# Filler products on TensorE placed elsewhere: ten ahead of the first turns, seven around them, fifteen in the attention chain

### What is the reference?

```python
mod = (_silu(L0_c) @ L0_wmod).reshape(L0_c.shape[0], 6, 1, -1)
sa, ca, ga, sb, cb, gb = (mod[:, 0], mod[:, 1], mod[:, 2], mod[:, 3], mod[:, 4], mod[:, 5])
ga = (2 * (ga >= 0) - 1) * jnp.maximum(jnp.abs(ga), 0.25)
gb = (2 * (gb >= 0) - 1) * jnp.maximum(jnp.abs(gb), 0.25)
h = _layernorm(x, axis=-1) * (1 + ca) + sa
x = x + ga * _L0_attn_ref(h, ...)       # q, k, v, g projections, rope, elu + 1,
                                        # S += k^T v, Z += sum k over chunks of 64,
                                        # g * (q S) / (q Z), then @ Wo.T + bo
h = _layernorm(x, axis=-1) * (1 + cb) + sb
x = x + gb * _L0_ffn_ref(h, ...)        # silu(h up) * (h gate), then down; ternary weights
```

### What was edited?

`keep_busy(6)` and the unused `fill` go. A filler product is now one that goes to the last 128 columns of bank 2, which no other step writes while fillers run; the first one waits for the constants, those of the attention chain wait for semaphores (`pre_masked`, `o_copied`) that earlier steps of PE's program have waited for or caused. Ten stand ahead of `turn_rows(0)`, two behind each of the first two turns, three behind the third, five ahead of `turn_output(0, 0)`, six between `turn_norm(0, 0)` and `turn_norm(0, 1)`, and two behind each of `project_output(1, 0)` and `project_output(1, 1)`: 32 in all. The order of all else stays.

```diff
--- before.py
+++ after.py
@@ -1001,16 +1001,28 @@
 
         @block.tensor
         def _(pe):
-            def keep_busy(products, b=2):
+            def fill(start=False):
+
+                nc.tensor.matmul(bank[2][:, 3 * P:4 * P], mean_mat[:], mean_mat[:], start=start, stop=True, skip_group_check=True)
+
+            def fill_first():
 
                 pe.wait_ge(const_made, 3)
-                for _ in range(products):
-                    nc.tensor.matmul(bank[b][:, 0:P], mean_mat[:], mean_mat[:], start=True, stop=True)
-
-            def fill():
-
-                pe.wait_ge(rope_multiplied, len(UNITS))
-                keep_busy(1, unit_bank[1])
+                fill(start=True)
+
+            def fill_open():
+
+                fill()
+
+            def fill_masked():
+
+                pe.wait_ge(pre_masked, 1)
+                fill()
+
+            def fill_copied():
+
+                pe.wait_ge(o_copied, TILES)
+                fill()
 
             def mod_columns():
 
@@ -1263,10 +1275,26 @@
                         last.then_inc(y2_made, 1)
 
 
+            fill_first()
+            fill_open()
+            fill_open()
+            fill_open()
+            fill_open()
+            fill_open()
+            fill_open()
+            fill_open()
+            fill_open()
+            fill_open()
             turn_rows(0)
+            fill_open()
+            fill_open()
             turn_rows(1)
-            keep_busy(6)
+            fill_open()
+            fill_open()
             turn_rows(2)
+            fill_open()
+            fill_open()
+            fill_open()
             project_unit(0, "k")
             project_unit(1, "k")
             project_half("v", 0)
@@ -1304,6 +1332,11 @@
             numerator_states(0)
             numerator(0)
             project_half("v", 7)
+            fill_masked()
+            fill_masked()
+            fill_masked()
+            fill_masked()
+            fill_masked()
             turn_output(0, 0)
             turn_output(0, 1)
             sum_kv(1)
@@ -1314,11 +1347,21 @@
             numerator_states(1)
             numerator(1)
             turn_norm(0, 0)
+            fill_copied()
+            fill_copied()
+            fill_copied()
+            fill_copied()
+            fill_copied()
+            fill_copied()
             turn_norm(0, 1)
             turn_output(1, 0)
             turn_output(1, 1)
             project_output(1, 0)
+            fill_copied()
+            fill_copied()
             project_output(1, 1)
+            fill_copied()
+            fill_copied()
             up_gate(0, 0)
             up_gate(0, 1)
             turn_norm(1, 0)
```

### What did one profiled run look like?

One profiled execution on the slowest core, in us unless ns is written; L12 is line 12 of the kernel. 1 busy time (PEld: TensorE's weight loads), 2 busy tenths in 40 slices (PEclk: granted clock), 3 DMA queues, 4 the chain that ended last, 5 costly groups with the idle time before them and its releaser, 6 DMA issues.

```text
span 97.5 us, 2273 instructions; the slowest of 8 cores (96.3 to 97.5 us)
## 1 busy us (share of the span) xinstructions
PE 80.6 (83%) x866; PEld 68.6 (70%) x866; DVE 74.2 (76%) x170; ACT 62.6 (64%) x111; POOL 56.3 (58%) x68
## 2 busy tenths in 40 slices
PE   0000599999999999999999996991899999999970
PEld 0000397898886789999878884880678988888850
DVE  0449888999999098999828999999977769554551
ACT  5044599929999999999989159040642866766000
POOL 7145525659699745769975890687003400999310
PEclk9999999999999999999999999999759999999998
DMA  2799999999999000000000000000000000000032
GB/s 29 184 202 272 315 293 364 341 274 334 353 353 310 29 7 0 0 0 0 7 0 0 3 7 0 0 7 0 0 0 0 10 0 0 0 0 7 0 123 92
DMA packets 3711, 9.54 MB, mean 98 GB/s; under 512 B 370, under 2 KB 1522, under 8 KB 3188
## 3 DMA queue, kind: packets, MB, share of 16 engines
q1 hardware_dynamic: 3700, 9.40, 31.2%
HBM read 8.87 MB, written 0.52 MB: 96 GB/s over the span
## 4 chain that ended last, share of the span: by engine, by line
PE 70%; DVE 14%; DMA 4%; POOL 4%; issue 3%; ACT 1%; SPq 1%; DVEq 0%; POOLq 0%
PE bank L1076 9%; PE bank L1078 8%; PE bank L1080 8%; PE bank L1240 7%; PE bank L1241 7%; PE bank L1046 5%; DMA x_sb<-in_x 4%; PE bank L1084 4%; PE bank L1258 4%; PE bank L1207 4%; PE bank L1260 4%; DVE w L791 3%; PE bank L1008 3%; PE bank L1120 2%; POOL rstd L326 2%
## 5 line engine op out<-in xcount | busy, mean ns | idle before, releaser
L1076 PE MATMUL bank<-wa_hi,n_hi 128*128 128x256 f16 x80 | 22.2, 278 | 0.0
L1078 PE MATMUL bank<-wa_lo,n_hi 128*128 128x256 f16 x80 | 22.2, 277 | 0.0
L1080 PE MATMUL bank<-wa_hi,n_lo 128*128 128x256 f16 x80 | 22.1, 276 | 0.0
L1046 PE MATMUL bank<-small,n 128*128 128x128 f32 x32 | 6.2, 334 | 10.8 <-ACT n L526 10.8
L336 POOL TENSOR_TENSOR turned<-turned 128x512 f32<-128x512 f32 x10 | 14.6, 1473 | 0.7 <-DVE turned L681 0.7
L1240 PE MATMUL bank<-n_hi,w 128*128 128x256 f16 x64 | 14.1, 273 | 0.0
L1241 PE MATMUL bank<-n_lo,w 128*128 128x256 f16 x64 | 14.1, 272 | 0.0
L342 POOL TENSOR_TENSOR n_lo<-o,n_hi 128x512 f16<-128x512 f32 x7 | 9.6, 1378 | 7.4 <-DVE n_hi L666 7.4
L1046 PEld LDWEIGHTS bank<-small,n 128*128 128x128 f32 x32 | 4.3, 168 | 12.1 <-issue 10.3
L681 DVE TENSOR_TENSOR turned<-bank,rope 128x1024 f32<-128x1024 f32 x10 | 12.1, 1220 | 0.5
L377 POOL TENSOR_TENSOR wa<-n 128x512 f16<-128x512 f32 x7 | 8.7, 1266 | 6.5 <-ACT n L557 6.5
(11 more groups left out here) (123 smaller groups left out, 196.6 us busy)
## 6 DMA issues: line engine op xcount, KB each, us to landing
x_sb<-in_x SPq DMA_DIRECT2D x8, 256.0 KB, 7.0
wf<-in_w_up SPq DMA_DIRECT2D x1, 1024.0 KB, 11.6
wmod<-in_w_mod_b SPq DMA_DIRECT2D x1, 1024.0 KB, 14.7
wf<-in_w_gate SPq DMA_DIRECT2D x1, 1024.0 KB, 17.2
wf<-in_w_down SPq DMA_DIRECT2D x1, 1024.0 KB, 18.9
wa<-in_w_vqg SPq DMA_DIRECT2D x1, 768.0 KB, 9.2
wmod_t<-in_w_mod_a SPq DMA_DIRECT2D x1, 512.0 KB, 6.5
wa<-in_w_k SPq DMA_DIRECT2D x1, 256.0 KB, 7.7
```

Of the source, the lines that this page charges most:

```text
L1046: last = nc.tensor.transpose(dst[:, c], src[:, c * P:(c + 1) * P], ident)
L1076: nc.tensor.matmul(dst[:, s], n1_hi[:, g, c, toks], wa_hi[:, c, cols], start=s == 0 and c == 0, stop=False, skip_group_check=True)
L1078: nc.tensor.matmul(dst[:, s], n1_hi[:, g, c, toks], wa_lo[:, c, cols], start=False, stop=False, skip_group_check=True)
L1080: nc.tensor.matmul(dst[:, s], n1_lo[:, g, c, toks], wa_hi[:, c, cols], start=False, stop=False, skip_group_check=True)
```

### How long did it take before?

| | |
|---|---|
| time, median of 3 runs | 99.9 us (99.55 to 100.36) |
| the profiled execution, its own time | 99.29 us |
| its span, slowest core (7) | 97.5 us |
| spans of cores 0 to 7 | 96.6, 96.4, 96.9, 96.4, 96.8, 96.3, 96.6, 97.5 us |
| mean granted clock of cores 0 to 7 | 0.982, 1.000, 0.977, 0.977, 1.000, 1.000, 0.982, 0.978 |
| PE, DVE, ACT, POOL busy on core 7 | 83%, 76%, 64%, 58% |
| PE's share of the chain that ended last | 70% (DVE 14%) |

### Faster or slower?

The kernel now needs 0.64% less time.

| | before | after |
|---|---|---|
| time, median of 12 runs each, taken side by side | 99.78 us | 99.25 us |
| ratio | | 0.9936 (95% interval 0.9916 to 0.9957) |
| span of the slowest core in the profile | 97.5 us (core 7) | 97.4 us (core 3) |
| spans of all cores | 96.3 to 97.5 us | 95.8 to 97.4 us |
| mean granted clock | 0.977 to 1.000 | 0.947 to 0.998 |

What follows compares the result with a forecast made beforehand. PE was taken to bound the kernel from about 16 us, except the attention chain (57 to 69 us, DVE). Between 0.65 us gained on clock-losing cores and 0.85 us lost on others, it took 0.4 us: 99.5 us, range 98.7 to 100.4 us.

Steps and rivals of the forecast that it cites:

- The six fillers cost nothing and keep the clock: Between the two norm turns: six fillers fall into PE's 1.96 us wait, cost nothing and help keep the clock up.
- The four fillers around the last output projections cost 0.85 us: Among and behind the output projections: four fillers stand on PE's path, costing 0.85 us at full clock, with no later wait.
- A lost clock costs 1.5 us: Output projections behind the norm-turn wait: 3.50 us on core 7 against 1.97 us; fillers save 1.5 us on five cores.
- A gain of 0.4 us: Whole kernel: small gain on the 99.9 us median, with cores that lost their clock gaining 0.65 us, others losing 0.85 us.
- The five fillers ahead of the first output turn are mostly hidden: Ahead of the first output turn: five fillers overrun a 0.7 us wait by 0.2 us, mostly hidden by DVE's queue.
- The start gives almost nothing: First two projections: they wait for DVE until 16.38 us and POOL until 18.68 us, neither earlier with other fillers.
- The low clock reaches the second projection and costs about 1 us: Start, strongest way to the slower side: thinner fillers between turns leave PE at low clock, adding about 1 us, giving 100.9 us.

### Why was the prediction right in direction and size, and what in it was off?

The prediction was 99.5 us, a gain of 0.4 us; 0.53 us was measured. The main cause of the measured gain of 0.6% (99.78 to 99.25 us, ratio 0.9936) is the clock behind the attention chain. Before, PE waited about 2 us for DVE between two norm turns, and on five of eight cores the granted clock then fell from 1.00 (2.4 GHz) to 0.50 (1.2 GHz): the way from the second norm turn to the first up product took 4.29 to 4.68 us instead of 3.14 us. With six fillers in that wait, and the others in place, the clock stayed at 1.00 on every core. Without those six, and all else as in the changed kernel, seven of eight cores lost the clock and the time was 1.15% above that of the kernel before (101.36 us, ratio 1.0115). With the fillers of the chain alone, and the start as before, the gain was there (ratio 0.9947, 0.9912 to 0.9982); with those of the start alone it was not (1.001, 0.9968 to 1.0053).

The Trainium skill says in "TensorE: Matmul & The Clock Gate", section "What's actually happening", that an idle array runs at 1.2 GHz and a busy one at 2.4 GHz. The windows here show these two levels: on core 7 before, the granted clock was 1.00, then 0.50 in the full window from 70 to 72 us, and the values between are windows in which it changed.

Point by point:

- **The six fillers cost nothing and keep the clock.** Right. The wait went from 1.96 to 0.63 us on core 7, and the time from the end of the last value projection to the second norm turn stayed at 9.70 us. That the six are needed is shown; that they would do without the five ahead of the output turn is not.
- **The four fillers around the last output projections cost 0.85 us.** Right. The stretch took 4.03 us with them and 3.14 us without, at full clock in both: 0.89 us, on every core. Taking them out alone gave 98.68 us, ratio 0.9868 (0.9799 to 0.9936), some 0.7% below the 0.9936 (0.9916 to 0.9957) of the full change, though the two intervals overlap a little; the 0.89 us of the traces is the firmer number. They bought nothing: the clock was 1.00 without them too.
- **A lost clock costs 1.5 us.** Mis-sized as a value for all five cores. It was 1.48 to 1.54 us on cores 2, 3 and 7, and 1.15 and 1.19 us on cores 0 and 6, where the clock fell and came back earlier against the work. So the net gain of a core that had lost its clock was 0.26 to 0.65 us and not 0.65 us, and one that had kept it lost 0.89 us. The mean over the eight profiled cores of this stretch hardly moved (4.00 to 4.03 us). The median fell all the same because the time is that of the slowest core, and in the profile of before that was the latest of those that had lost their clock: start of the second projection plus this stretch was 23.44 us there at most, and 23.32 us after. The other runs agree: in 15 runs of the kernel before, the slowest core always had a lowered mean clock (0.978 to 0.983), while 44 of the 120 cores read 0.993 or more. With the chain's fillers alone, the mean span of all cores was the same (97.10 against 97.08 us) and that of the slowest was 0.54 us shorter (97.89 against 98.43 us).
- **A gain of 0.4 us.** Close to the 0.53 us, and in part by luck. The sum gave 0.65 us for a core that had lost its clock and -0.85 us for one that had kept it; the 0.4 us was chosen between them and not worked out. Its ground, that the time is that of a core that has lost its clock, fits all 15 runs.
- **The five fillers ahead of the first output turn are mostly hidden.** They were hidden wholly. The size of the overrun was right, but not by the prediction's own terms: five fillers at 0.21 us are 1.07 us, which would overrun a wait of 0.7 us by some 0.35 us and not by 0.2 us. From start to start PE had 0.89 us free there, and the turn now comes after 1.12 us, 0.23 us later. The second norm turn stands 9.70 us behind the end of that projection in both kernels, since DVE's work sets its time.
- **The start gives almost nothing.** Right in the sum, but the way there was not as described. The prediction had the start tied to DVE's low part of the key weights and POOL's low part of the rows only, and took no account of what the ten early fillers do to the clock. In the changed kernel it rose and fell again on seven of eight cores: the ten fillers end at 5.9 to 6.6 us, PE then has nothing until 8.8 to 9.6 us, and on core 0 the granted clock was 0.50 from 10 to 18 us. Its first projection was then so slow that the second started 0.39 us after its rows were ready. Over the eight cores the second projection started at 18.52 us on average before and after.
- **The low clock reaches the second projection and costs about 1 us.** The prediction named this as the way to the slower side, and it exists. The time from the first projection to the second is at most 2.33 us on 16 cores with the old start, and 2.44 to 2.94 us on 6 of the 32 cores profiled with the new one. In three of those four profiles (without the chain's fillers, without the four on the path, and without the six in the wait) the slowest core was one of these six. The worst, in the run without the four on the path, took 2.94 us, and 40.2 us for the long stage behind instead of 39.74 to 39.91 us, about 1 us in all. The kernel with the chain's fillers less the four, and with the old start, was not run; these rows suggest that it might be the better one.

### What carries over to other kernels?

Filler products cost nothing where they lie inside a wait of the matrix engine that ends with another engine's work, and little or nothing where they overrun it but a later wait takes that back (0.23 us here). Six in a wait of 2 us were worth more than 1 us on the cores that had lost their clock. Fillers between products that run back to back were plain work on the path (0.89 us for four) and bought no clock, so each group is best tried without the others. Where the metric is the slowest of eight cores, a loss that strikes some cores in one run and others in the next weighs more than its mean: here the mean span of the cores did not move, and that of the slowest fell by 0.54 us.

### What did the runs show of the hardware?

- A wait of 1.96 to 1.98 us behind a busy stretch took the clock on some cores and not on others, in one and the same program: on five of eight cores in the kernel before, on five of eight with the start's fillers alone, on seven of eight with all fillers but the six in the wait. By the mean granted clocks of 15 further runs of the kernel before, it did so on 76 of 120 cores. With 1.3 us of fillers in it, leaving 0.6 us, it fell on none of the 24 cores profiled with all fifteen chain fillers or with eleven of them.
- A clock raised by fillers far ahead of the work was gone again before the work came. With the changed kernel the ten at the start ran PE from 1.95 to 5.92 us on core 0, PE then had nothing for 2.92 us, and the granted clock was down before 10 us. The full clock came at 15 to 19 us on the eight cores, no earlier than in the kernel before (14 to 18 us, by the distance of PE's starts). PE's windows of core 0 after:

```profile
4.00:6.00 2.00, 1.92 (x13) 1.00 0.96 249
6.00:8.00 2.00, 0.00 (x0) 1.00 1.12 256
8.00:10.00 2.00, 1.17 (x6) 0.62 0.92 263
...
16.00:18.00 2.00, 2.00 (x11) 0.50 1.00 320
18.00:20.00 2.00, 2.00 (x17) 0.82 0.96 297
```

- The granted clock of a profile doesn't show the low clock before its first change. On core 7 before, it reads 1.00 from the start, but products of 256 columns started 0.21 us apart until 17.9 us and 0.11 us apart after that. The Trainium skill, in "TensorE: Matmul & The Clock Gate", section "Back-to-back issue gap", puts the distance of two isolated products' starts at the columns over 1.2 GHz at the low level and over 2.4 GHz, plus 2.5 ns, at the high one. An estimate from it for 256 columns is 0.213 and 0.109 us, and the traces agree with 0.21 and 0.11 us. So the mean granted clocks of two kernels can't be compared when one of them changes its clock early: core 0 reads 1.000 with the chain's fillers alone and 0.947 with the changed kernel, and its second projection starts at 19.05 and 19.16 us.
